# Key comparison moved from VectorE to ScalarE, and step gathers moved among the source gathers, in a graph attention layer

### Which function is being tuned?

```python
h = relu(layernorm(x)) @ W_node                     # [100000, 64]
attn = a_src[src] + a_dst[dst] + edge_attr @ W_edge # per head, a_* = h . attn_*
attn = leaky_relu(attn, 0.2)
attn = exp(attn - max(0, segment_max(attn, dst))[dst])
attn = attn / (segment_sum(attn, dst)[dst] + 1e-8)
out = segment_sum(h[src] * attn, dst)
y = out + h
return x + layernorm(y) * gamma + beta
```

### Which lines change?

The one-hot tiles of the chunk stage are made by ScalarE: `Abs(key_row - key)` for each tile into `same`, then `Relu(1 - same)` over the chunk (keys are whole numbers). VectorE stored `keys`; now it stores `-keys`. The key rows get three slots in place of two, and each is free again after the `Abs`. ScalarE matches chunk 0 ahead of the first exponents, chunk 1 behind the first weights, chunk 2 behind carry 1, chunk 3 behind the last weights, and chunk c+2 behind carry c. TensorE takes the sums of chunk 1 ahead of the tails of chunk 2. The step gathers go to other places among the source gathers.

```diff
-    fetch_at = {5: [0], 8: [1], 12: [2], 16: [3], 20: [4], 23: [5, 6, 7], 25: [8], 27: [9]}
+    fetch_at = {4: [0], 7: [1], 10: [2], 14: [3], 17: [4], 21: [5, 6], 22: [7], 24: [8], 26: [9]}
...
             def load_keys(c):
-                if c >= 2:
-                    sp.wait_ge(same_ready, c - 1)
+                if c == 2:
+                    sp.wait_ge(peaks_ready, 1)
+                if c >= KEY_SLOTS:
+                    sp.wait_ge(keys_off, c - KEY_SLOTS + 1)
...
             turn_weights(3)
-            for c in range(1, NC):
+            take_sums(1)
+            take_tails(2)
+            turn_carry(2)
+            for c in range(2, NC):
...
+            def match_keys(c):
+
+                a, n = chunk_at[c], chunks[c]
+                act.wait_ge(keys_in[c % KEY_SLOTS], 16 * (c // KEY_SLOTS + 1))
+                if c == 0:
+                    act.wait_ge(peaks_turned, 1)
+                    act.wait_ge(tops_ready, 1)
+                if c == 2:
+                    act.wait_ge(lines_turned, 1)
+                if c >= SAME_SLOTS:
+                    act.wait_ge(summed, c - SAME_SLOTS + 1)
+                at = same[:, c % SAME_SLOTS, 0:n, :]
+                for j in range(n):
+                    last = nc.scalar.activation(at[:, j, :], key_rows[:, c % KEY_SLOTS, j, :], ACT.Abs, bias=less_key[:, a + j:a + j + 1])
+                last.then_inc(keys_off, 1)
+                act.wait_ge(keys_off, c + 1)
+                nc.scalar.activation(flat(at), flat(at), ACT.Relu, bias=1.0, scale=-1.0).then_inc(same_ready, 1)
+
+            match_keys(0)
             exponents(0)
             copy_weights(0)
+            match_keys(1)
+            copy_carry(0)
             exponents(1)
-            copy_carry(0)
             copy_weights(1)
             exponents(2)
+            copy_carry(1)
+            match_keys(2)
             copy_weights(2)
             exponents(3)
-            copy_carry(1)
             copy_weights(3)
+            match_keys(3)
             for c in range(2, NC):
                 copy_carry(c)
+                if c + 2 < NC:
+                    match_keys(c + 2)
...
-            def match_keys(c):
-
-                if c >= SAME_SLOTS:
-                    dve.wait_ge(summed, c - SAME_SLOTS + 1)
-                a, n = chunk_at[c], chunks[c]
-                dve.wait_ge(keys_in[c % 2], 16 * (c // 2 + 1))
-                V.tensor_tensor(same[:, c % SAME_SLOTS, 0:n, :], key_rows[:, c % 2, 0:n, :],
-                                keys[:, a:a + n].unsqueeze(2).broadcast_to([P, n, P]), ALU.is_equal).then_inc(same_ready, 1)
```

More of the change, by code:

```diff
@@ L55, in gnn_layer_kernel @@
     NONE = float(1 << 20)
-    X_SLOTS, H_SLOTS, LD_SLOTS, NODE_SLOTS, SAME_SLOTS, Y_SLOTS = 3, 3, 5, 3, 3, 4
+    X_SLOTS, H_SLOTS, LD_SLOTS, NODE_SLOTS, SAME_SLOTS, KEY_SLOTS, Y_SLOTS = 3, 3, 5, 3, 3, 3, 4
     order = []
@@ L107, in gnn_layer_kernel @@
         scatter_idx = sb("scatter_idx", [P, NT], i32)
-        keys = sb("keys", [P, NT])
+        less_key = sb("less_key", [P, NT])
         dst_f = sb("dst_f", [P, GR, P + 1])
@@ L205, in gnn_layer_kernel @@
         final = ExitStack()
-        key_rows = sb("key_rows", [P, 2, U, P], scope=final)
+        key_rows = sb("key_rows", [P, KEY_SLOTS, U, P], scope=final)
         sums = ExitStack()
@@ L297, in gnn_layer_kernel @@
         terms_ready = sem("terms_ready")
-        keys_in = [sem(f"keys_in{s}") for s in range(2)]
+        keys_in = [sem(f"keys_in{s}") for s in range(KEY_SLOTS)]
+        tops_ready = sem("tops_ready")
+        keys_off = sem("keys_off")
         same_ready = sem("same_ready")
@@ L497, in load_keys @@
             def load_keys(c):
-                if c >= 2:
-                    sp.wait_ge(same_ready, c - 1)
+                if c == 2:
+                    sp.wait_ge(peaks_ready, 1)
+                if c >= KEY_SLOTS:
+                    sp.wait_ge(keys_off, c - KEY_SLOTS + 1)
                 n = chunks[c] * P
-                sp.dma_start(key_rows[:, c % 2].rearrange("p t q -> p (t q)")[:, 0:n],
+                sp.dma_start(key_rows[:, c % KEY_SLOTS].rearrange("p t q -> p (t q)")[:, 0:n],
                              key_table[chunk_at[c]:chunk_at[c] + chunks[c], :].rearrange("t q -> (t q)").partition_broadcast(P))\
-                    .then_inc(keys_in[c % 2], 16)
+                    .then_inc(keys_in[c % KEY_SLOTS], 16)
             def place_carry(c):
@@ L518, in _ @@
                 clear_out(u)
+            load_keys(2)
             for c in range(NC):
                 place_carry(c)
-                if c + 2 < NC:
-                    load_keys(c + 2)
+                if c + KEY_SLOTS < NC:
+                    load_keys(c + KEY_SLOTS)
             for u in range(NU + 2):
@@ L1092, in prepare_dst @@
                 dve.wait_ge(prep_turned, 1)
-                V.tensor_copy(keys[:, :], psX[:, 0:NT])
+                V.tensor_scalar(less_key[:, :], psX[:, 0:NT], -1.0, None, ALU.mult)
                 V.tensor_copy(scatter_idx[:, :], psX[:, BANK:BANK + NT]).then_inc(prep_taken, 1)
@@ L1259, in _ @@
             dve.wait_ge(peaks_ready, 1)
-            link(V.tensor_tensor(top, peak[:, :, :, :], peak_r[:, :, :, :], ALU.max))
+            V.tensor_tensor(top, peak[:, :, :, :], peak_r[:, :, :, :], ALU.max).then_inc(tops_ready, 1)
             dve.wait_ge(peaks_turned, 1)
@@ L1268, in arguments @@
             def arguments(g):
+                dve.wait_ge(tops_ready, 1)
                 for ends, same_end in ((0, same_first), (1, same_last)):
@@ L1328, in _ @@
             arguments(0)
-            match_keys(0)
             terms(0)
@@ L1333, in _ @@
             terms(1)
-            match_keys(1)
             arguments(2)
@@ L1339, in _ @@
             terms(2)
-            match_keys(2)
             for c in range(1, NC):
@@ L1343, in _ @@
                     terms(c + 2)
-                    match_keys(c + 2)
                 if c + 1 < NC:
```

### Where does the old version spend its time?

The page is one execution under the profiler, slowest core; times in us unless marked ns, Lnnn a source line. Parts: engine busy times, 40 slices in busy tenths (PEclk is TensorE's granted clock), DMA queues, the critical chain, the costliest instruction groups (busy, mean ns, idle before and its releaser), DMA issues.

```text
span 1233.4 us, 18010 instructions
## 1 busy us (share of the span) xinstructions
PE 624.3 (51%) x5077; PEld 602.2 (49%) x5077; DVE 1021.3 (83%) x3029; ACT 630.4 (51%) x2336; POOL 851.2 (69%) x820
## 2 busy tenths in 40 slices
PE   2458876667570756565499999999400000000000
PEld 2457776666570756554399999999400000000000
DVE  5899988898892968898878888878589999999757
ACT  5379998778680955363100000000067676776535
POOL 5777777777777777721077887788777677776760
PEclk9879999798885877687555555555555555555555
DMA  4458987898792859955423333323579999999754
GB/s 109 145 160 287 280 303 237 274 306 270 241 331 78 276 170 360 364 180 159 150 103 137 108 107 135 109 107 112 188 247 352 354 352 350 352 351 330 272 201 177
DMA packets 157236, 281.39 MB, mean 228 GB/s; under 512 B 33356, under 2 KB 90085, under 8 KB 157136
## 3 DMA queue, kind: packets, MB, share of 16 engines
q1 hardware_dynamic: 110354, 185.81, 44.6%
q10 hardware_dynamic: 20126, 67.03, 14.8%
q0 software_dynamic: 26656, 27.40, 8.3%
HBM read 188.05 MB, written 94.79 MB: 229 GB/s over the span
## 4 chain that ended last, share of the span: by engine, by line
POOL 59%; issue 20%; DVE 8%; DMA 6%; PE 3%; ACT 3%; ACTq 0%; SPq 0%; POOLq 0%; DVEq 0%
POOL out_dram L592 34%; POOL rows L558 24%; DMA hot<-step_dst 2%; DMA out_dram<-rows,scatter_idx 2%; ACT relu_row L851 2%; DVE stats L1036 1%; PE psH L637 1%; POOL step_row L558 1%; DMA y_agg<-out_dram 1%; DVE hot L1157 1%; DMA more_hot<-step_dst 1%; PE psT L626 1%; DMA a_step<-nodes_a,step_node 1%; PE psC L637 1%; DVE rows L1059 1%
## 5 line engine op out<-in xcount | busy, mean ns | idle before, releaser
L592 POOL DMA_INDIRECT out_dram<-rows,scatter_idx x394 | 448.2, 1137 | 181.4 <-issue 130.0
L558 POOL DMA_INDIRECT rows<-in_x_dram,src_idx x394 | 379.0, 962 | 126.4 <-issue 119.8
L851 ACT ACTIVATE relu_row<-x_in,shift 128x64 f32<-128x64 f32 x784 | 193.6, 341 | 45.6 <-DVE var L1042 45.6
L626 PE MATMUL psT<-ident,relu_row 128*128 128x128 f32 x589 | 94.5, 308 | 102.2 <-ACT relu L844 90.2
L934 ACT COPY carry_row<-psT 14x68 f32<-14x68 f32 (+3 forms) x30 | 6.1, 204 | 252.2 <-PE psT L805 252.2
L626 PEld LDWEIGHTS psT<-ident,relu_row 128*128 128x128 f32 x589 | 75.6, 159 | 114.2 <-issue 102.0
L1036 DVE BATCH_NORM_STATS2 stats<-x_in 128x6 f32<-128x64 f32 x784 | 104.2, 209 | 9.0 <-DMA x_in<-in_x_dram 9.0
L851 ACT ACTIVATE relu_row<-rows,shift 128x64 f32<-128x64 f32 x394 | 97.3, 338 | 14.5 <-DVE var L1042 13.5
L637 PE MATMUL psH<-w_pair,relu 128*128 128x136 f32 (+1 forms) x674 | 100.9, 312 | 0.0
L637 PE MATMUL psC<-w_pair,relu 128*128 128x136 f32 (+1 forms) x672 | 97.3, 305 | 0.0
L637 PEld LDWEIGHTS psH<-w_pair,relu 128*128 128x128 f32 x674 | 97.3, 224 | 0.0
(11 more groups left out here) (197 smaller groups left out, 1328.0 us busy)
## 6 DMA issues: line engine op xcount, KB each, us to landing
hot<-step_dst ACTq DMA_DIRECT2D x58, 512.0 KB, 7.0
x_in<-in_x_dram SPq DMA_DIRECT2D x55, 448.0 KB
nodes_h<-h_row SPq DMA_DIRECT2D x55, 448.0 KB
out_dram<-zeros SPq DMA_DIRECT2D x55, 448.0 KB
y_h<-nodes_h SPq DMA_DIRECT2D x55, 448.0 KB, 6.4
y_agg<-out_dram SPq DMA_DIRECT2D x55, 448.0 KB, 7.3
y_x<-in_x_dram SPq DMA_DIRECT2D x55, 448.0 KB, 5.1
out_dram<-y_out ACTq DMA_DIRECT2D x55, 448.0 KB, 6.8
```

Of the source, the lines that this page charges most:

```text
L558: nc.gpsimd.indirect_dma_start(out=to, out_offset=None, in_=table, in_offset=bass.IndirectOffsetOnAxis(ap=index, axis=0)).then_inc(done, 16)
L592: nc.gpsimd.indirect_dma_start(out=out[:, :], out_offset=bass.IndirectOffsetOnAxis(ap=scatter_idx[:, j:j + 1], axis=0), in_=rows[:, j, 0:F ...
L626: last = nc.tensor.transpose(psT[:, m * P:(m + 1) * P], flat(relu_row[:, q % 2, 2 * m:2 * m + 2, :]), ident[:, :])
L851: last = nc.scalar.activation(relu_row[:, q % 2, j, :], unit_slot(q)[:, j, :], ACT.Relu, bias=shift[:, q % 4, j:j + 1], scale=2.0)
```

### What were the times without the change?

| what | value |
|---|---|
| median time | 1237.6 us |
| the profiled execution: its own time / its span | 1235.2 us / 1233.4 us |
| VectorE / ScalarE / GpSimd / TensorE busy | 1021.3 / 630.4 / 851.2 / 624.3 us |
| last step gather issued / last scaled source rows | 528.8 / 573.0 us |
| TensorE's waits for a step gather, 330 to 400 us / 400 to 460 us with the first one's end | 29.0 / 38.6 us |
| first / last scatter starts | 615.0 / 1196.2 us |
| 640 to 700 us: TensorE, VectorE, ScalarE busy | 60.00, 49.92, 1.23 of 60 us |
| 1000 to 1060 us: VectorE busy, DMA share, GpSimd busy | 58.78 of 60 us, 0.99, 46.90 us |
| comparison L1283: count, busy, mean | 30, 57.3 us, 1910 ns |

### What was predicted before the run?

Source gathers were to bound the node stage, scatters the end: 1237.6 - 20 - 28 + 6 = 1195.6 us. With the y stage ending at about the same time, 1197 us was likeliest, range 1182 to 1216.

### Did it help?

The edit saved 2.9% of the run time.

With the change the kernel takes 1201.0 us (median of 4 runs, 1200.0 to 1202.4) where the kernel before, in the same comparison, takes 1237.1 us: a ratio of 0.9711, 95% interval 0.9696 to 0.9726. That is 36.1 us less. The profiled execution has a span of 1199.3 us (before: 1233.4).

A forecast was written before the change was run, and what follows sets the result against it.

The forecast's parts named there:

- the node stage gets 20 us shorter, bounded by the source gathers: Before the chunk stage: earlier step gathers end the node stage near 552 in place of 573 us, a gain of 20.
- GpSimd's source gathers were to end at 531 us, unchanged: Node stage: GpSimd's own stream of source gathers still ends at 531 us, so the 46 us can't all be won.
- 20 us were to follow behind them: Node stage: the last units still need about 20 us behind the end of GpSimd's source gathers.
- the comparison costs 1.1 us per chunk, 28 us in all: Chunk stage: scatters falling on VectorE's comparison stretch, costing about 1.1 us per chunk, some 28 us over 27 chunks.
- ScalarE fits in: Chunk stage: ScalarE's new work takes 5.8 us per chunk, inside TensorE's 9.26 us per chunk.
- ScalarE's matching of chunk 2, ahead of the last exponents, costs 6 us once: Chunk stage's start: this matching delays the last exponents and weights, which chunk 1's sums wait for, by 6 us once.
- would by itself end at about the same time: Y stage: VectorE and DMA nearly full, it starts 14 us earlier and ends about when the sum does; likeliest 1197 us.
- sum of 1195.6 us: Whole kernel: 1237.6 less 20 for the node stage, less 28 for the comparison, plus 6 at the chunk stage's start.

### Why was the prediction right?

The kernel took 1201.0 us in place of 1237.1, against a forecast of 1197 with a range of 1182 to 1216. The gain of 36.1 us has two causes of nearly equal size, each shown alone. The first is the step gathers (GpSimd's indirect DMAs for the attention terms of the destinations) at earlier places: alone they gave 1217.2 us, 20.7 us less, since TensorE no longer waits 29 us for one of them. The second is the key comparison that left VectorE. It gave 1219.5 us, 18.4 us less, with the step gathers at their old places. What it saved was not VectorE's time. The comparison read two tiles in SBUF and held up the GpSimd scatters that started inside it, and the end of the kernel hung on these scatters: in the chain of waits that ended last they made up 34% of the span, and the end came 37 us behind the last one. With the comparison put back beside ScalarE's matching, its result unused, the kernel took 1222.3 us. With 2.2 us of work per chunk in its place that had one input in PSUM, it took 1202.6 us.

Point by point:

- **Forecast: the node stage gets 20 us shorter, bounded by the source gathers.** It did: it ended at 553.5 in place of 573.3 us. But the working behind it had two errors that cancel. GpSimd's source gathers were to end at 531 us, unchanged. They ended at 540.3, 8.1 us later than before, mostly since GpSimd waited once, 7.5 us, for node terms. And 20 us were to follow behind them; it was 13. Two of TensorE's waits for step gathers are left, 6.0 and 13.1 us, so of 46 us of such waits 19 remain.
- **Forecast: the comparison costs 1.1 us per chunk, 28 us in all.** The cause was right and the size near. From chunk 1's first scatter to the last one, the stream took 535.8 in place of 565.5 us, 29.7 us less. In the whole kernel before, the comparison held 26 scatters beyond their usual 0.98 us, by 27.6 us together, 1.06 us each (27 times the 1.1 would be 29.7). Of the 29.7 us measured, 26.0 go with the comparison. Another 6.4 us come from the multiplication that VectorE kept, which the forecast saw stretch a scatter but gave no term, and 2.7 us were lost elsewhere. That the total came so near 28 is in part luck.
- **Which operations hold a scatter.** The Trainium skill, page "SBUF — State Buffer", section "SBUF: two separate sides", says that VectorE and GpSimd share one pair of ports as an exclusive lock, and that a VectorE operation with two SBUF inputs contends for it with a GpSimd operation that reads SBUF. The traces agree in which operations hold a scatter. After the change 70 of 394 scatters take over 1.01 us, and each of them ends 0.85 to 0.89 us behind a VectorE operation of two SBUF inputs: 24 behind the multiplication, 45 behind the y stage's addition, whose result goes to PSUM, and one behind a third. None of the 44 scatters that start inside the y stage's last addition, with one input in PSUM and the other and the result in SBUF, takes that long. The same section says that whichever of the two starts first has the lock for its whole instruction and the other waits. On VectorE's side no such wait shows: its 27 multiplications of 14 tiles all took 1.07 to 1.08 us.
- **Forecast: ScalarE fits in.** Right: 5.9 us measured, 5.8 forecast (its terms, 14 times 0.30 and 1.5, make 5.7), in a chunk of 9.26 us, with 3.2 us of idle time left. The Trainium skill, page "ScalarE: Activation LUTs", section "What ACT_TABLE_LOAD costs", gives an activation with a bias per partition as about 280 ns plus 0.833 ns for each element, by which, as an estimate, a 128-wide one takes 387 ns; the trace has 384 to 386.
- **Forecast: ScalarE's matching of chunk 2, ahead of the last exponents, costs 6 us once.** The size was right: chunk 1's first scatter came 21.8 us after the kernel's first one, in place of 15.7. The reason was only half right. Chunk 1's sums, which wait for that matching, started 2.9 us later against the first scatter (11.4 in place of 8.5). The other 3 us come from the tails of chunk 2, which TensorE now takes behind these sums and VectorE scans before it divides chunk 1. With the match moved behind the last weights, the y stage's start came only 0.6 us closer to the first scatter and the time stayed at 1201.7 us, since TensorE then waited 2.2 and 1.9 us for the matches of chunks 2 and 3.
- **Forecast: the y stage "would by itself end at about the same time", 1197 us.** This is the term that was mis-sized, by 4 us. The y stage (sums added to h, then normalized) started 14.5 us earlier, as forecast. The forecast leaves it some 325 us from its first addition to the end (1197, less 1.8 for the difference of time and span, less its start at 870.1). It took 329.2, with VectorE at 57 to 59 of 60 us and the DMA share at 0.90 to 1.00 from 940 to 1180 us, and it ended last. The last scatter moved by 43.8 us. With the 37 us that follow a last scatter when the scatters set the end, the span would have been 1189.4 us, but it was 1199.3, so some 10 us of the scatters' gain don't count. The forecast's sum of 1195.6 us added up the scatters' path alone, which no longer set the end. That it came near the time is luck.

### What carries over to other kernels?

Where GpSimd issues indirect DMAs on the path to the end, look at which VectorE operation each stretched one falls on. Taking an operation of two SBUF inputs off VectorE can pay even if VectorE is never the bound. One with an input in PSUM may stay; a result in PSUM alone doesn't help (45 of 47 scatters held). When a stream of work is sped up, size the path that runs beside it from its own start and length: it takes over, and the rest of the gain stops there. A long wait for a transfer that was queued late is cheap to remove, but what it gives is capped by the next stream behind it, here the source gathers on the same queue.

### What did the runs show of the hardware that was not expected?

- A scatter that is held up ends a fixed time after the VectorE operation. It is 0.85 us behind the spare comparison (651.75 against 650.90 us), 0.86 behind the old one (654.87 against 654.01), and 0.85 and 0.86 behind the multiplication (657.21 against 656.36 us after the change, 659.31 against 658.45 in the run with PSUM work). The longest scatter behind one comparison in the kernel before took 2.62 us, 1.64 more than the usual 0.98. Scatters that start ahead of such an operation were not held, even by little: one at 874.97 us after the change took 0.98 us, with the y stage's addition at 875.09.
- Only the third scatter of the kernel was held through several such operations in a row (4.34 us before, 2.41 after). The runs don't show why.
- The gains of the two parts alone, 20.7 and 18.4 us, add up to 39.1, within 3 us of the 36.1 of both. With the comparison still on VectorE the scatters set the end; with it on ScalarE the y stage ended last, with the step gathers at their old places (327.2 us from its start) as at the new ones (329.2).
- The same node stage code ended 2.4 us apart in the profiled executions of two kernels that differ only behind it, so effects of 2 us can't be read from absolute times there.
